# Attention stage of a fused graph, attention and expert kernel: work moved between engines and between iterations

### Which function is being tuned?

```python
x = x + gnn0(layernorm(x), adj)
x = x + ffn0(layernorm(x))            # the stage that is changed, and the experts behind it
x = x + gnn1(layernorm(x), nodemask, adj)
x = x + ffn1(layernorm(x))

def ffn0(x):                           # 4 heads of 32, 2 key/value heads, 8 experts, 2 chosen
    h = rmsnorm(x, ln1_w)
    q, k, v = rope(h @ wq.T), rope(h @ wk.T), h @ wv.T
    scores = q @ k.T / sqrt(32)
    att = softmax(where(causal, scores, -1e30))
    x = x + (att @ v) @ wo.T
    flat = rmsnorm(x, ln2_w)
    probs = softmax(flat @ router_w.T)
    tp, ti = top_k(probs, 2)
    tp = tp / (sum(tp) + 1e-9)
    out = sum over e of weight_e * ((silu(flat @ w1[e].T) * (flat @ w3[e].T)) @ w2[e].T)
    return x + out
```

### What does the change do?

- The statistics and the roots of a group are made one iteration ahead. POOL forms both variances in one operation; the shift of the normalised rows moves from POOL to DVE, as does the residual addition.
- The causal mask is no longer added by DVE: TensorE first writes it into the score banks by a product with the identity in bf16, and the scores accumulate on it. Maximum and subtraction then read the score banks (PSUM) directly.
- DVE no longer adds the two rotated halves of q. TensorE transposes both halves into one bank. The halves of k are still added by DVE, twice, into two copies.
- The router reads the unscaled rows, and its logits are scaled by DVE. ScalarE scales the rows themselves ahead of the exponential, not ahead of the router.
- Experts are chosen in iteration g+4 and ranked; places are worked out at the start of iteration g+5, where both were in g+5. The row writes follow one iteration sooner. The combining weights of all tiles are made once, behind the plan.

```diff
-        mv = sb("mv", [P, 2, GT, 2])
+        mv = sb("mv", [P, T, 2])
-        minus = sb("minus", [P, 2, GT])
-        qk = sb("qk", [P, 2, GT, 2 * H, HD])
+        kk = sb("kk", [P, GT, KV, 2, HD])
-        fT_ps = ps[:, 3, :].rearrange("p (t f) -> p t f", f=P)
+        fT_ps = ps[:, 5, :].rearrange("p (t f) -> p t f", f=P)
-        lg_ps = ps[:, 5, 0:GT * NE].rearrange("p (t e) -> p t e", e=NE)
-        rank_ps = ps[:, 5, 384:384 + TB * NE].rearrange("p (t e) -> p t e", e=NE)
+        lg_ps = ps[:, 3, 256:256 + GT * NE].rearrange("p (t e) -> p t e", e=NE)
+        rank_ps = ps[:, 3, 384:384 + TB * NE].rearrange("p (t e) -> p t e", e=NE)
...
+                for k in range(2):
+                    need(eng, scattered[2 * par + k], 32 * (g - 2 * par - 1))
                 eng.tensor_copy(slot[:, par], c.place[:, :, tiles]).then_inc(s.slot_ok, 2)
-                eng.wait_ge(s.ex_ok, g + 1)
...
+            def weights():
+
...
+                eng.tensor_tensor(ex[:, :, 0:NE], lg[:], m1[:].unsqueeze(2).broadcast_to([P, T, NE]), ALU.subtract).then_inc(s.ex_in, 1)
+                eng.tensor_tensor(ex[:, :, NE], m2[:], m1[:], ALU.subtract).then_inc(s.ex_in, 1)
+                eng.wait_ge(s.ex_ok, 1)
                 step(eng.tensor_reduce(zsum[:], ex[:, :, 0:NE], AX, ALU.add))
                 step(eng.scalar_tensor_tensor(wa[:], zsum[:], 1e-9, ex[:, :, NE], ALU.mult, ALU.add))
                 step(eng.tensor_scalar(wa[:], wa[:], 1.0, None, ALU.add))
-                step(eng.reciprocal(wb[:], wa[:]))
-                step(eng.tensor_tensor(c.weight[:, 1, tiles], wb[:], ex[:, :, NE], ALU.mult))
-                step(eng.tensor_copy(c.weight[:, 0, tiles], wb[:]))
+                step(eng.reciprocal(c.weight[:, 0, 0:T], wa[:]))
+                step(eng.tensor_tensor(c.weight[:, 1, 0:T], c.weight[:, 0, 0:T], ex[:, :, NE], ALU.mult))
...
+                def ahead(t):
+                    statistics(i + 1, 1 - b, t)
...
                 if live(g) and q % 2 == 0:
-                    eng.wait_ge(s.lg_ok, g + 1)
-                    route(g, 0, statistics)
+                    route(g, 1, ahead, (q - 1) % U // 2)
...
-                        statistics(t)
-                g = i
...
+                        ahead(t)
+                if live(i + 1):
+                    moments(i + 1, 1 - b)
...
-                    eng.tensor_tensor(s_sb[:, b].rearrange("p t h n -> p h t n"), s_ps, causal, ALU.add).then_inc(s.centred, 1)
+                    eng.tensor_reduce(mx[:], s_ps, AX, ALU.max).then_inc(s.centred, 1)
...
-                    eng.tensor_reduce(mx[:], s_sb[:, b], AX, ALU.max).then_inc(s.centred, 1)
-                g = i - 2
-                if live(g):
-                    eng.wait_ge(s.centred, 3 * g + 2)
-                    eng.tensor_tensor(s_sb[:, b], s_sb[:, b], mx[:].unsqueeze(3)
-                                      .broadcast_to([P, GT, H, N]), ALU.subtract).then_inc(s.centred, 1)
+                    eng.wait_ge(s.centred, 2 * g + 1)
+                    eng.tensor_tensor(s_sb[:, b].rearrange("p t h n -> p h t n"), s_ps, mx[:].unsqueeze(3)
+                                      .broadcast_to([P, H, GT, N]), ALU.subtract).then_inc(s.centred, 1)
+                g = i
+                if live(g):
+                    eng.wait_ge(s.rr_ok, 2 * g + 2)
+                    need(eng, s.h_ok, g - 1)
+                    eng.scalar_tensor_tensor(shift[:, b], mv[:, tile4(i), 0], -1.0, rr[:, b, GT:2 * GT], ALU.mult, ALU.mult)\
+                       .then_inc(s.shift_ok, 1)
...
+                    need(eng, s.qkT_done, g)
...
-                    eng.tensor_tensor(qk[:, 1 - b, :, 0:H], t4[:, :, 0:H], h4[:, :, 0:H], ALU.add)
-                    for k in range(KV):
-                        one = slice(H + k, H + k + 1)
-                        m = eng.tensor_tensor(qk[:, 1 - b, :, H + 2 * k:H + 2 * k + 2], t4[:, :, one].broadcast_to([P, GT, 2, HD]),
-                                              h4[:, :, one].broadcast_to([P, GT, 2, HD]), ALU.add)
+                       .then_inc(s.turned, 1)
+                    eng.wait_ge(s.turned, 2 * g + 1)
+                    k1, k2 = (a[:].rearrange("p (t a) d -> p t a d", t=GT)[:, :, H:H + KV] for a in (turn, half))
+                    for a in range(2):
+                        m = eng.tensor_tensor(kk[:, :, :, a], k1, k2, ALU.add)
                     m.then_inc(s.turned, 1)
...
+                g = i - 4
+                if live(g):
+                    eng.wait_ge(s.lg_done, g + 1)
+                    eng.wait_ge(s.r3_ok, 2 * g + 2)
+                    eng.tensor_tensor(lg[:, tile4(g), :], lg_ps, r3[:, tile4(g)].unsqueeze(2).broadcast_to([P, GT, NE]), ALU.mult)\
+                       .then_inc(s.lg_ok, 1)
...
-                    route(g, 1, normalise, (q - 1) % U // 2)
+                if live(g) and q % 2 == 1:
+                    eng.wait_ge(s.lg_ok, g + 1)
+                    route(g, 0, normalise)
...
-            pipeline(eng, body, LAG, unroll=U, lead=U - 1)
+                g = i - 4
+                if live(g) and q % 2 == 1:
+                    eng.wait_ge(s.rank_done, g + 1)
+                    eng.tensor_tensor(rank[:], rank_ps, c.tab[:, T_REGION:T_REGION + NE].unsqueeze(1)
+                                      .broadcast_to([P, TB, NE]), ALU.add).then_inc(s.rank_got, 2)
+                g = i - 3
+                if live(g):
+                    eng.wait_ge(s.x1_ok, g + 1)
+                    eng.tensor_tensor(c.x[:, tile4(g), :], c.x[:, tile4(g), :], f[:, (q + 1) % U], ALU.add).then_inc(s.x_ok, 1)
+            pipeline(eng, body, LAG + 1, groups=G - 1, unroll=U, lead=U + 1)
             work_out(eng)
+            weights()
...
+            def roots(g, k):
+                eng.wait_ge(s.stats, 2 * g + 2)
+                alone(eng, c.passed)
+                eng.tensor_tensor(var[:, k].rearrange("p (k t) -> p k t", k=2), mv[:, tile4(g), 1].unsqueeze(1).broadcast_to([P, 2, GT]),
+                                  eps[:], ALU.add).then_inc(s.rr_ok, 1)
+                eng.wait_ge(s.rr_ok, 2 * g + 1)
+                need(eng, s.h_ok, g - 1)
+                need(eng, s.f_ok, g - 1)
+                eng.tensor_tensor(rr[:, k], var[:, k], c.minus_half[:], ALU.pow).then_inc(s.rr_ok, 1)
...
-                g = i
-                if live(g):
-
-                    eng.wait_ge(s.stats, 2 * g + 2)
+                g = i - 4
+                if live(g):
+                    eng.wait_ge(s.ssq_ok, g + 1)
                     alone(eng, c.passed)
-                    eng.tensor_scalar(minus[:, b], mv[:, b, :, 0], -1.0, None, ALU.mult)
-                    eng.tensor_scalar(var[:, b, 0:GT], mv[:, b, :, 1], 1.0, EPS, ALU.mult, ALU.add)
-                    eng.tensor_scalar(var[:, b, GT:2 * GT], mv[:, b, :, 1], 1.0 + EPS_RMS, EPS_RMS * EPS, ALU.mult, ALU.add)\
-                       .then_inc(s.rr_ok, 1)
...
-                    eng.tensor_tensor(rr[:, b], var[:, b], c.minus_half[:], ALU.pow).then_inc(s.rr_ok, 1)
-                    eng.wait_ge(s.rr_ok, 3 * g + 2)
-                    eng.tensor_tensor(shift[:, b], minus[:, b], rr[:, b, GT:2 * GT], ALU.mult).then_inc(s.rr_ok, 1)
...
-                for g, half in ((i - 6, 0), (i - 7, 1)):
-                    last = (q - 6 - half) % U
+                    eng.tensor_scalar(var3[:, b], ssq[:, b], 1.0 / D, EPS_RMS, ALU.mult, ALU.add).then_inc(s.r3_ok, 1)
+                    eng.wait_ge(s.r3_ok, 2 * g + 1)
+                    eng.tensor_tensor(r3[:, tile4(g)], var3[:, b], c.minus_half[:, 0:GT], ALU.pow).then_inc(s.r3_ok, 1)
+                if isinstance(i, int) and i == 0:
+                    roots(0, 0)
+                if live(i + 1):
+                    roots(i + 1, 1 - b)
+                for g, half in ((i - 5, 0), (i - 6, 1)):
+                    last = (q - 5 - half) % U
...
+                        eng.wait_ge(s.flat_ok, g + half)
...
-                    fq = f[:, (q + 1) % U]
-                    eng.tensor_tensor(c.x[:, tile4(g), :], c.x[:, tile4(g), :], fq, ALU.add).then_inc(s.x_ok, 1)
-            pipeline(eng, body, LAG + 2, unroll=U, lead=U - 3)
+            pipeline(eng, body, LAG + 2, groups=G - 1, unroll=U, lead=U)
...
+                g = i - 4
+                if live(g):
+                    eng.wait_ge(s.fT_done, g + 1)
+                    need(eng, s.lg_done, g - 1)
+                    eng.activation(fT[:, b], fT_ps, ACT.Copy, scale=c.ln2).then_inc(s.fT_ok, 1)
...
-                g = i - 2
-                if live(g):
-                    eng.wait_ge(s.centred, 3 * g + 3)
-                    eng.activation(s_sb[:, b], s_sb[:, b], ACT.Exp, scale=float(1.0 / np.sqrt(np.float32(HD)))).then_inc(s.e_ok, 1)
                 g = i - 4
                 if live(g):
                     eng.wait_ge(s.r3_ok, 2 * g + 2)
                     need(eng, scattered[q], 32 * (g - q))
                     for t in range(GT):
```

(171 more changed lines are left out.)

114 lines of the change are left out of this document (40 added, 74 removed).

### Where does the old version spend its time?

The page is one execution under the profiler, slowest core; times in us unless marked ns, Lnnn a source line. Parts: engine busy times, 40 slices in busy tenths (PEclk is TensorE's granted clock), DMA queues, the critical chain, the costliest instruction groups (busy, mean ns, idle before and its releaser), DMA issues.

```text
span 1096.7 us, 27016 instructions
## 1 busy us (share of the span) xinstructions
PE 844.6 (77%) x8097; PEld 705.8 (64%) x8098; DVE 716.6 (65%) x2337; ACT 585.1 (53%) x1463; POOL 519.4 (47%) x709
## 2 busy tenths in 40 slices
PE   1989477676676750399999999996158999899987
PEld 1868466566565640399999999996034655556564
DVE  2676577887778737166666666664357888778753
ACT  2566457556465530256565665654137667565753
POOL 3456424488778787482121110001766666656210
PEclk9998689898889855599999999998569999999999
DMA  9600000011010112142222222221111121111100
GB/s 232 180 3 1 2 1 2 7 36 33 28 31 27 40 42 67 58 123 77 61 77 61 58 60 59 60 60 41 43 35 42 42 55 50 39 48 39 30 20 20
DMA packets 75296, 54.52 MB, mean 50 GB/s; under 512 B 20034, under 2 KB 68366, under 8 KB 75086
## 3 DMA queue, kind: packets, MB, share of 16 engines
q1 hardware_dynamic: 62429, 29.63, 10.1%
q0 software_dynamic: 9904, 19.71, 6.4%
q10 hardware_dynamic: 2880, 4.19, 1.4%
HBM read 31.47 MB, written 22.02 MB: 49 GB/s over the span
## 4 chain that ended last, share of the span: by engine, by line
PE 53%; DVE 19%; issue 10%; POOL 9%; ACT 5%; DMA 2%; SPq 1%; DVEq 1%; ACTq 0%; POOLq 0%
PE d_ps L1141 17%; PE d_ps L1149 8%; PE e_ps L1599 5%; POOL rows L788 4%; PE e_ps L1674 3%; PE e_ps L1603 3%; PE e_ps L1672 2%; PE d_ps L1132 2%; PE b_ps L957 1%; DVE b_mx L680 1%; DVE e_st L1421 1%; DVE b_turn L696 1%; DVE b_s_sb L676 1%; POOL e_got L1312 1%; PE e_ps L1630 1%
## 5 line engine op out<-in xcount | busy, mean ns | idle before, releaser
L1141 PE MATMUL d_ps<-d_rT,d_ws 128*128 128x128 f32 x1632 | 207.4, 277 | 0.1
L1312 POOL DMA_INDIRECT e_got<-picked,e_at x128 | 124.9, 976 | 155.3 <-SPq L1118 98.2
L1141 PEld LDWEIGHTS d_ps<-d_rT,d_ws 128*128 128x128 f32 x1632 | 194.7, 194 | 2.5 <-DVE d_hid L1204 1.5
L1200 DVE SCALAR_TENSOR_TENSOR d_u<-d_th,d_ps 128x384 f32<-128x384 f32 x136 | 75.4, 554 | 110.8 <-ACT d_th L1179 110.8
L788 POOL DMA_INDIRECT rows<-b_flat,b_slot x128 | 127.6, 997 | 38.6 <-issue 38.6
L1149 PE MATMUL d_ps<-w,d_hid 128*128 x816 | 113.5, 275 | 0.5 <-DVE d_hid L1204 0.5
L1149 PEld LDWEIGHTS d_ps<-w,d_hid 128*128 128x128 f32 x816 | 102.1, 192 | 0.7 <-issue 0.7
L1166 ACT ACTIVATE d_y<-d_ps 128x128 f32<-128x128 f32 x136 | 37.8, 278 | 114.6 <-PE d_ps L1149 114.6
L1523 ACT ACTIVATE e_z<-x,e_shift,e_rstd 128x128 f32 (+1 forms) x128 | 52.7, 482 | 79.2 <-POOL e_shift L1306 79.1
L1204 DVE SCALAR_TENSOR_TENSOR d_hid<-d_u,d_ps 128x384 f32<-128x384 f32 x136 | 75.3, 554 | 6.4 <-PE d_ps L1141 0.3
L1171 ACT ACTIVATE d_rT<-d_ps,cols 128x128 f32<-128x128 f32 x136 | 49.4, 363 | 44.1 <-PE d_ps L1132 44.1
(11 more groups left out here) (289 smaller groups left out, 2092.3 us busy)
## 6 DMA issues: line engine op xcount, KB each, us to landing
d_rows<-rows SPq DMA_DIRECT2D x136, 64.0 KB, 1.8
picked<-d_y SPq DMA_DIRECT2D x136, 64.0 KB, 1.6
out<-x SPq DMA_DIRECT2D x16, 256.0 KB, 2.4
w<-in_w SPq DMA_DIRECT2D x1, 2728.0 KB
rows<-b_flat,b_slot POOLq DMA_INDIRECT x128, 2.2
masked<-in_nodemask POOLq DMA_DIRECT2D x16, 128.0 KB, 3.4
e_got<-picked,e_at POOLq DMA_INDIRECT x128, 2.6
adj<-in_adj SPq DMA_DIRECT2D x8, 128.0 KB, 10.1
```

Source lines behind the costliest of these rows:

```text
L1141: m = eng.matmul(out[:, cols], ws[:, b, k, cols], rT[:, b], start=True, stop=True)
L1200: eng.scalar_tensor_tensor(u[:, b], th[:, b], 1.0, a_ps[b], ALU.add, ALU.mult).then_inc(s.u_ok, 1)
L1312: eng.indirect_dma_start(got[:, q, k, t, :], None, c.dram["picked"], bass.IndirectOffsetOnAxis(ap=at[:, q, k, t:t + 1], axis=0)).then_inc( ...
```

### How fast was the old version?

| what | value |
|---|---|
| time, median of 3 runs | 1096.67 us (1093.77 to 1098.89) |
| the profiled execution | 1098.85 us, span 1096.7 us |
| busy over the span | PE 77%, DVE 65%, ACT 53%, POOL 47% |
| busy in 110 to 410 us (the attention stage) | PE 196.92, DVE 217.20, ACT 165.24, POOL 192.59 us of 300 |
| granted TensorE clock there | 0.84 |
| busy in 410 to 430 us | PE 3.07, DVE 14.47, ACT 0.95, POOL 15.43 us of 20 |
| busy in 430 to 460 us | PE 3.50, DVE 7.55, ACT 1.98, POOL 16.12 us of 30 |
| chain that ended last, 400 to 470 us | POOL's row writes (L788) 51.1%, issue 19.3% |

### Did it help?

The kernel now needs 3.3% less time.

| | before | after |
|---|---|---|
| time, median of 4 runs each | 1097.15 us | 1061.39 us (1058.89 to 1061.97) |
| ratio, 95% interval | | 0.9673 (0.9645 to 0.9702) |
| profiled execution, span | 1098.85, 1096.7 us | 1058.89, 1057.1 us |
| start of the maximum, first (iteration 2) and last (17) | 135.80, 380.20 us | 133.75, 352.04 us |
| mean iteration between them (15) | 16.29 us | 14.55 us |

The change made the kernel 35.8 us faster by the medians (39.6 us by the two profiled spans, which lie at opposite ends of the runs' ranges). All of it lies ahead of the last row write, which lands 41.7 us earlier: 26.1 us from fifteen shorter iterations, 13.6 us from a shorter drain (72.1 to 58.5 us from the last maximum to the landing), 2.05 us from an earlier start.

The account below looks back on a forecast made before the run. DVE was taken to bound the steady attention iterations and POOL's row writes the drain; 29 us from iterations, about 16 us and 5 us from the tail, sum 50 us, from 1096.67 us to about 1047 us, range 1024 to 1073 us.

Parts of the forecast that it names:

- The direction and the bound: Attention stage: DVE bounds the steady iterations, POOL's row writes the drain; faster by over 0.5% was given 0.89.
- The steady iteration: Attention loop: one iteration was put at 15.3 us, 1.8 us less than the 17.1 us before.
- The gain over the iterations, 29 us: Attention loop: 1.8 us less an iteration, over 16 iterations 29 us.
- The mask addition: DVE in the attention loop: 1.20 us an iteration taken off the path.
- the way to a slower kernel: Attention loop: held score banks, ranking and transposes add 2.5 us an iteration, about 1117 us; slower by over 0.5%: 0.07.
- The addition for q: DVE in the attention loop: 0.69 us an iteration taken off the path.
- four transposes at 399 ns: TensorE in the attention loop: four more transposes, 1.6 us, which start without waiting for DVE's addition.
- the router's logits: Attention loop: the logits no longer hold up the next maximum; no size given.
- The residual addition on DVE: Attention loop: DVE gains an estimated 0.7 us; POOL loses 1.26 us, needs about 14 us an iteration and stays hidden.
- The combining weights, some 1 us off DVE: DVE in the attention loop: some 1 us of combining weights taken off the path per iteration.
- The tail, 21 us: Drain with POOL alone: row writes one iteration sooner save about 16 us, residual additions dropped there 5 us more.
- Behind the stage: Experts and what follows the attention stage: claimed to stay as they were.

### Why was the prediction right, and where its terms were wrong?

**The main cause of the 35.8 us.** Before the change TensorE stood waiting for DVE in the attention loop, 40.3 us in eight iterations of 17.4 us; after it, 5.4 us in eight of 15.3 us, at a clock of 0.94 instead of 0.88. All its waits together fell from 44.9 to 19.7 us; for ScalarE it now waits 14.3 us instead of 4.6 us. The largest single lever is that experts are chosen beside the normalisation, while TensorE works, and no longer ahead of the next maximum: putting choice, ranks and places back into one iteration cost 31.0 us (1067.05 to 1098.01 us, both with the row writes an iteration later). It does not act by itself: the same split on the kernel before gained 6.3 us (1089.99 us), because TensorE went on waiting for DVE's sums of q and k, 25.7 us in eight iterations. The parts do not add up one by one; the gain came when both waits had gone. What took away the wait for the sums is not shown. It is no single step that DVE lost: on the changed kernel it stayed at 1.3 us in eight iterations with the sum of q back on DVE, and TensorE's wait for the rotated halves came to 2.2 us with the mask addition back on DVE. By the timeline several parts share it: before, TensorE went from the v products through one other step of products to q's and needed both sums (0.69 and 0.75 us); now the router's products (1.06 us) stand in between as well, and q's products need only the halves. These were not tried apart.

**The direction and the bound.** Forecast: faster, with DVE's chain as the bound of the iteration and POOL's row writes as the bound of the drain. Both held before the change; after it the loop runs through TensorE and ScalarE. The steady iteration was put at 15.3 us and measured 15.30 us; that the two agree so well is luck, since the terms behind the figure were wrong in both directions. The time of 1061.39 us lies within the range, 14.4 us above the 1047 us expected.

**The gain over the iterations, 29 us.** It was 26.1 us: fifteen iterations from 16.29 to 14.55 us in the mean. The forecast multiplied the steady difference by 16; the steady part gained 2.09 us an iteration (17.39 to 15.30 us), the iterations in which the pipeline fills less. The size was nearly right, its parts were not:

- The mask addition was counted as 1.20 us off the path. Moving it to TensorE cost time: with DVE adding the mask again the changed kernel took 1052.59 us, 8.8 us less. Over eight steady iterations TensorE then waited as long as in the changed kernel (19.5 and 19.7 us) and was busy 98.9 instead of 102.4 us, so by this count the cost is the work of the mask products; these and the earlier release of the banks were not tried apart.
- The forecast named as the way to a slower kernel that the score banks are held through maximum and subtraction, while TensorE's v products need one of them, and that the ranking waits for DVE's choice. In the changed kernel TensorE waits 1.9 us for the subtraction and, ahead of the scores, 3.5 us until DVE has read the ranks, in eight iterations: both waits are real, and neither decides. The hold can be dear: with DVE adding the mask and only the wait for the subtraction, then one addition of 1.2 us later, put back, the time was 1083.44 us.
- The reads of the banks cost nothing: the maximum took 1198 ns from the bank and 1220 ns from SBUF. The Trainium skill, VectorE: DVE Perf Modes, section "The perf-mode tier table (the rule you actually need)", gives reductions one speed from either memory; the trace agrees.
- The addition for q was counted as 0.69 us off DVE's path. With it back on DVE the kernel took 1074.12 us, 12.7 us more, but not for DVE's sake: TensorE then waited 2.90 us for a copy of ScalarE's and ran at a clock of 0.50, half speed (1.2 of 2.4 GHz), behind it. With the eight products done besides, for nothing, the time was 1060.79 us. So with TensorE kept at work the sum on DVE shows no cost (1060.79 against 1061.39 us), and the extra products, booked as a cost, pay. The Trainium skill, TensorE: Matmul & The Clock Gate, section "Why this matters for your kernels", warns of idle gaps between bursts of products; here the clock was 0.50 behind the gap of 2.90 us.
- The price booked for TensorE's part in this, four transposes at 399 ns or 1.6 us, read the duration of one as its cost. Before the change they overlapped: two in a row started at 233.02 and 233.24 us, so four take about 0.85 us. In the changed kernel the eight products of q are 16 instructions, which started from 222.94 us on and had made way for k's transposes at 224.83 us. With the sum back on DVE eight transposes, four of them q's, took 0.93 us. From these rows the products cost an estimated 1.4 us more than q's four transposes; that this is near 1.6 us is luck.
- That the choice of experts moves away from ahead of the next maximum had no price of its own; the forecast said only, in half a sentence, that the router's logits no longer hold the maximum up. With choice, ranks and places put back into one iteration the time rose by 31.0 us, the largest effect of any part put back. Some of it is TensorE's clock: 12 unused products in TensorE's wait brought 1098.01 us to 1090.43 us.
- The residual addition on DVE was estimated at 0.7 us and took 0.69 us; POOL stayed hidden, as forecast: 13.0 us an iteration with the issue of its writes, where about 14 us had been put. The combining weights, some 1 us off DVE, were not tried alone.

**The tail, 21 us.** This is the step that failed: "the row writes start one iteration sooner, so the tail shrinks by about 16 us", and 5 us for residual additions. It measured 13.6 us. In the drain POOL is the only engine that sets the pace, so an iteration of lead is worth its eight writes and not a whole iteration: with the writes alone put back the drain grew by 10.07 us, 8 x 1.26 us. The remaining 3.5 us fit the residual additions: three of them stood in the drain before, 2.09, 1.25 and 1.25 us of POOL, and taken off POOL on the kernel before with the split, they shortened the drain by 4.8 us.

**Behind the stage** nothing was expected; the two traces differ there by 2.1 us (644.4 and 646.5 us), which the runs do not explain. It is within what the kernels run showed there (643.1 to 649.0 us from the last landing to the end), though the experiments changed nothing behind the stage. Added up, 26.1 us of iterations, 13.6 us of drain and 2.05 us of an earlier start, less 2.1 us behind the stage, are the 39.6 us between the two profiled runs; the medians, 35.8 us apart, show 3.8 us less, which is the spread of the runs.

### What carries over to other kernels?

Before pricing what a busy engine loses, list what the other engines wait for in the loop: busy time plus waits of one engine must fill the iteration, and a change is worth what it takes from those two. A part of a change that is worth 31.0 us when it is taken out may be worth 6.3 us when it is put in alone, because another wait takes its place. Work given to an engine that would wait otherwise can pay through that engine's clock, even where it relieves nobody, and freeing a buffer later can cost more than the step that frees it. In a drain with one engine left, count that engine's own operations, not iterations.

### What did the runs show of the hardware?

- TensorE with more to do finished sooner: eight products per iteration that are overwritten made the kernel 13.3 us faster (1074.12 to 1060.79 us), the clock of the steady part rising from 0.84 to 0.96.
- A wait of 2.90 us on TensorE was followed by a clock of 0.50; waits up to 1.4 us, in the run with the products added, left the mean clock at 0.96.
- One wait of a product for a subtraction that it did not need cost 30.8 us in 16 iterations (1052.59 to 1083.44 us), though the longest was 2.4 us; the clock of the steady part fell from 0.94 to 0.91 with it.
